# Layer 3's self-attention: value products of two neighbouring units taken together

## The chip, the cores and the metric

The kernel runs on one core of one Trainium2 chip. The metric is the device time of one execution in microseconds (us). The kernel before was run three times: median 3255.83 us, from 3252.84 to 3267.48 us.

## The reference

A decoder of four layers on an input of 2 x 1024 tokens with 256 features. Each layer is self-attention, cross-attention to a short context and a feed-forward block, each added to its input and normalised. The change is in layer 3's self-attention, which in the reference reads (16 heads of 16 features, causal):

```python
c_kv = x @ W_dkv.T
q = (x @ W_dq.T @ W_uq.T).reshape(B, T, nh, hs)
q_lat = einsum('bqhd,hdl->bhql', q, k_eff)
attn = einsum('bhql,bkl->bhqk', q_lat, c_kv) / sqrt(hs)
attn = softmax(where(causal, attn, -inf))
y = einsum('bhql,hld->bqhd', einsum('bhqk,bkl->bhql', attn, c_kv), v_eff)
x = layernorm(x + y)
```

## The kernel before

The program is a row of stages that run one after the other. One of them calls `packed_attention`, which is also used by other layers; layer 3's self-attention calls it under the name `l3a`.

**Steps and units.** Four heads are taken at once. Four turns of heads, two batches and two halves of 512 queries make 16 steps. A step on the first half of the queries has 4 units (a short step, numbers 0, 2, 4, ...), one on the second half has 8 (a long step, numbers 1, 3, ...). A unit is one block of 128 keys against 512, 384, 256 or 128 queries: the causal mask cuts the last four units of each step to 512 (masked in its first 128 columns), 384, 256 and 128.

**What one unit does.** *Scores* (L1047, with the mask product L1050): TensorE (PE) multiplies keys and queries of two heads into one of two pairs of PSUM banks, twice for the four heads. ScalarE (ACT) takes the exponential of each pair into `l3a_probs` (L1196), a ring of three buffers of weights. *Values* (L1076): PE multiplies the weights of the four heads, in fp32, each on 32 columns of the array, into bank 6, which collects all units of a step; extra columns of ones give the row sums. When the step's last values are in, ACT copies the bank out (L1155).

**Items.** Beside the units of step s, PE and VectorE (DVE) prepare step s+2: an item is one product of queries and keys (L1016) into one of three banks (`SA`), from which DVE takes the negative row maximum: L1221 for the unmasked ones (128x512), L1218 for the masked ones (128, 256, 384 or 512 wide). PE may be three items ahead of DVE (`maxed` at `a - NSA + 1`). A step's last item is the *turn* (L1024): the maxima are transposed, DVE splits them (L1229, L1231) and SP writes them beside the queries. The turn waits for all of the step's maxima. Another item is the *spread* (L1031): it waits for the inverse row sums of step s-2, which travel through two DMAs on POOL's queue, and DVE multiplies the output by it (L1235). In a short step the spread stands behind six items.

**What sets the order.** Each engine runs its instructions in the order written. `Plan.lay` deals the items out over the units by the columns that PE streams; PE's loop then writes, for each unit n: scores of unit n+1 for the first two heads, the items dealt there, scores for the other two heads, items, the values of unit n, items. The next lines set which values follow unit n, and how many buffers ACT may be ahead.

Of the kernel before, what the change touches and what calls it, by code (L numbers as in the profile page):

```python
# [28 lines left out]
P = 128  # L29
# [731 lines left out]
def packed_attention(k, name, plan, G, stack, q, kk, v_all, o_t, kv_of=1, q_pos=None, k_pos=None, gate=None, split=False, scratch=None, first=None):  # L761
# [15 lines left out]
    own_sums = dh < MR  # L777
# [9 lines left out]
    LEAD, INV, SPR = plan.lead, plan.invert_at, plan.spread_at  # L787
    pairs = not own_sums and G == 2
    SR = P // 4
    SLOTS = 5 if split else 4 if pairs else 3  # L790
    LAG = 2 if split else 0
    FULL = 3

# [31 lines left out]
    with Phase(k, name) as ph:  # L825
# [4 lines left out]
        in_scratch = FULL * G * QC  # L830
        probs = scratch[:, 0:in_scratch].rearrange("p (f g q) -> p f g q", g=G, q=QC) if split else ph.sb("probs", [P, SLOTS, G, QC])
        ph_hi, ph_lo = (ph.sb(n, [P, SLOTS, G, QC], F16) if split else None for n in ("p_hi", "p_lo"))
        v_hi, v_lo = (ph.sb(n, [P] + list(v_all.shape[1:]), F16) if split else None for n in ("v_hi", "v_lo"))
# [28 lines left out]
        with nc.Block() as block:  # L862
# [65 lines left out]
            def _(pool):  # L928
# [10 lines left out]
                if split:  # L939
                    pool.wait_ge(s_["v_upper"], 1)  # L940
                    pool.tensor_tensor(v_lo[:], v_all[:], v_hi[:], ALU.subtract).then_inc(s_["v_lower"], 1)
                    for n, (s, u) in enumerate(units):
                        w = QC - u.off
                        if not by_dve(n):
                            pool.wait_ge(s_["exps"], n + 1)
                            pool.tensor_tensor(ph_lo[:, n % SLOTS, :, 0:w], probs[:, n % FULL, :, 0:w], ph_hi[:, n % SLOTS, :, 0:w], ALU.subtract).then_inc(s_["low_pool"], 1)  # L946
                    return
# [9 lines left out]
                if paired:  # L957
                    for n in range(1, U, 2):
                        s, u = units[n]
                        d = u.off - units[n - 1][1].off  # L960
                        a_, b_ = probs[:, (n - 1) % SLOTS, :, :], probs[:, n % SLOTS, :, :]
                        w = QC - u.off
# [33 lines left out]
            def _(pe):  # L996
# [37 lines left out]
                def scores(n, pr):  # L1034
                    s, u = units[n]
                    st = steps[s]
                    slot = (s // 2) % LOADS
                    if u.first and pr == 0:
                        pe.wait_ge(m_ld[s % LEAD], 32 * (s // LEAD + 1))
                    w = QC - u.off  # L1040
                    x = n * PR + pr
                    if x >= 2:
                        pe.wait_ge(s_["exps"], x - 1)
                    for half in range(2):
                        p = 2 * pr + half
                        for d, r in enumerate(stack.rows):
                            ins = pe.matmul(SB[x % 2][:, half, 0:w], ks[slot][0:r, p if KH > 1 else 0, d, u.key:u.key + KR],  # L1047
                                            qs[slot][0:r, d, st.q0 // QC, p, u.off:QC], start=d == 0, stop=d == C - 1 and not u.masked)
                        if u.masked:
                            ins = pe.matmul(SB[x % 2][:, half, 0:P], k.ident_b[:], k.mask_t[:], start=False, stop=True)  # L1050
                    ins.then_inc(s_["b_done"], 1)

                def values(n):
                    s, u = units[n]
                    w = QC - u.off
                    if split:
                        pool_lows, dve_lows = lows(n)
                        pe.wait_ge(s_["low_pool"], pool_lows)
                        if dve_lows:
                            pe.wait_ge(s_["low_dve"], dve_lows)  # L1060
                        if n == 0:
                            pe.wait_ge(s_["v_lower"], 1)
                        if u.first and s:
                            pe.wait_ge(s_["evac"], EV * (s - 1) + 1)
                        terms = [(v_hi, ph_hi), (v_lo, ph_hi), (v_hi, ph_lo)]
                        for t, (v, p_part) in enumerate(terms):
                            for p, h in enumerate(steps[s].heads):
                                ins = pe.matmul(X[0][p * MR:(p + 1) * MR, u.off:QC], v[:, u.vb, (h // kv_of) * MR:(h // kv_of + 1) * MR], p_part[:, n % SLOTS, p, 0:w],
                                                start=u.first and t == 0, stop=u.last and t == 2)
                        return  # L1070
                    pe.wait_ge(s_["exps"], PR * (n + 1))
                    if u.first and s >= NX:
                        pe.wait_ge(s_["evac"], EV * (s - 1) + 1 if paired else EV * (s - NX + 1))
                    for p, h in enumerate(steps[s].heads):
                        v = v_all[:, u.vb, (h // kv_of) * MR:(h // kv_of + 1) * MR]
                        ins = pe.matmul(X[s % 2][p * MR:(p + 1) * MR, u.off:QC], v, probs[:, n % SLOTS, p, 0:w], start=u.first, stop=u.last)  # L1076
                    if own_sums or paired:
                        ins.then_inc(s_["values"], 1)

                def pair_totals(n):  # L1080
                    s, u = units[n - 1]
                    pe.wait_ge(s_["added"], adds[n // 2 + 1])
                    if n == 1:
                        pe.wait_ge(s_["cleared"], n_clear)
                    if u.first and s:
                        pe.wait_ge(s_["evac"], EV * s)
                    for p in range(G):
                        ins = pe.matmul(Y[p * SR:(p + 1) * SR, u.off:QC], ones[:], both[:, p, 0:QC - u.off], start=u.first, stop=units[n][1].last)  # L1088
                    ins.then_inc(s_["totaled"], 1)

                def totals(n):
                    s, u = units[n]
                    if n == 0:
                        pe.wait_ge(s_["cleared"], n_clear)
                    if split:
                        if u.first and s:
                            pe.wait_ge(s_["evac"], EV * s)
                        for half, p_part in enumerate((ph_hi, ph_lo)):
                            for p in range(G):
                                r0 = (half * G + p) * SR  # L1100
                                ins = pe.matmul(Y[r0:r0 + SR, u.off:QC], ones[:], p_part[:, n % SLOTS, p, 0:QC - u.off], start=u.first, stop=u.last)
                        ins.then_inc(s_["values"], 1)
                        return
                    n0 = plan.first_unit[s]
                    halves = parts_of(s)
                    if (n - n0) % halves < halves - 1:
                        return
                    for m in range(n - halves + 1, n + 1):
                        u, w = units[m][1], QC - units[m][1].off
                        half = (m - n0) % halves  # L1110
                        for p in range(G):
                            r0 = (half * G + p) * SR
                            ins = pe.matmul(Y[r0:r0 + SR, u.off:QC], ones[:], probs[:, m % SLOTS, p, 0:w], start=m - n0 < halves, stop=u.last or m + halves >= plan.first_unit[s + 1])
                        ins.then_inc(s_["values"], 1)
# [5 lines left out]
                for n in range(U):  # L1120
                    for pr in range(PR):
                        if n + 1 < U:
                            scores(n + 1, pr)
                        for a in beside[n][pr]:
                            item(a)
                    done = range(n, n + 1)
                    if split:
                        done = range(n - LAG - 1, n - LAG + 1) if n % 2 and n > LAG else ()
                    for m in done:
                        values(m)  # L1130
                    for a in beside[n][PR]:
                        item(a)
                    for m in done if not own_sums and not paired else ():
                        totals(m)
                    if paired and n % 2 == 0 and n:
                        pair_totals(n - 1)
                    for a in beside[n][PR + 1]:
                        item(a)
# [419 lines left out]
def l0_self_attention(k, x_in, x_out):  # L1558
# [7 lines left out]
    with ExitStack() as keep:  # L1566
# [222 lines left out]
        with nc.sbuf_tensor("l0_o_t", [P, EC, N], F32) as o_t:  # L1789
            packed_attention(k, "l0a", plan, 4, STACK_32, qt, kt, v_all, o_t, q_pos=q_pos, k_pos=k_pos, gate=gate, first=early)  # L1790
            project_columns(k, "l0o", o_t, EC, a["L0_attn_W_out"], x_in, pre=(a["L0_attn_out_ln_w"], a["L0_attn_out_ln_b"]))
# [3000 lines left out]
```

## Time and profile before

| | |
|---|---|
| three runs, median (lowest, highest) | 3255.83 us (3252.84, 3267.48) |
| span of the profiled execution | 3262.6 us |
| PE, DVE, ACT, POOL busy in the span | 2508.7, 1855.3, 1480.5, 996.1 us |
| the stage's exponentials (L1196 `l3a_probs`), 192 | 146.9 us |
| its masked maxima (L1218), 256 | 113.4 us |
| its items on PE (L1016), 384 | 116.1 us |
| its scores on PE (L1047), 384 | 103.1 us |

The profiled execution is one of its own, whose time is known as its span; it is 6.8 us longer than the median of the three runs. The page's fourth part, the chain that ended last, lies in the last stage, so the stage of the change is read from the views of its own stretch: busy time by window, the waits, and the timelines of PE and DVE. Busy times of engines overlap. PE's busy time contains its drains.

### The profile page before, as it was taken

The numbers are of one execution on the slowest core, as the hardware profiler recorded it, in microseconds if no ns is written. First come the engines' busy times: TensorE is split into PE (matmuls) and PEld (weight loads), VectorE is DVE, ScalarE is ACT, GpSimd is POOL, SyncE is SP. The second block draws the span as 40 slices with busy tenths as digits, with TensorE's granted clock in tenths as the row PEclk, the third lists the DMA queues.
The fourth block names the chain that finished last, engine by engine and source line by source line (L and its number), as shares of the span: only waits on it lengthen the run. The fifth ranks groups of instructions, "written<-read, shape, count | busy, mean of one in ns | idle before, by whom it ended". The sixth has DMA issues, their size and how long they took to land. (4 is left out here: it accounts for less than half of the span.)

```text
span 3262.6 us, 45065 instructions
## 1 busy us (share of the span) xinstructions
PE 2508.7 (77%) x15890; PEld 1399.0 (43%) x15890; DVE 1855.3 (57%) x5014; ACT 1480.5 (45%) x2984; POOL 996.1 (31%) x822
## 2 busy tenths in 40 slices
PE   6788885785667577888874669897776788859977
PEld 2323324564443233333352255564443333346666
DVE  6576655565645455555553558335432577656678
ACT  5334451453432156666641514224412355537876
POOL 1145561146347566666612300001101111101200
PEclk9889998897878789999986869997687799978989
DMA  3311101610444411111002210001000322114023
GB/s 112 94 43 42 42 2 36 229 54 19 125 154 101 108 47 46 35 41 46 17 15 67 34 39 1 10 4 30 14 1 33 74 28 28 16 48 123 1 78 104
DMA packets 186942, 174.52 MB, mean 53 GB/s; under 512 B 52777, under 2 KB 160042, under 8 KB 186462
## 3 DMA queue, kind: packets, MB, share of 16 engines
q1 hardware_dynamic: 172030, 153.84, 16.8%
q0 software_dynamic: 9408, 12.56, 2.5%
q10 hardware_dynamic: 5280, 5.24, 0.5%
q8 instruction: 127, 2.08, 0.3%
q14 instruction: 97, 0.79, 0.1%
HBM read 117.62 MB, written 57.40 MB: 54 GB/s over the span
## 5 line engine op out<-in xcount | busy, mean ns | idle before, releaser
L946 POOL TENSOR_TENSOR l1a_p_lo<-res,l1a_p_hi 128x1024 f16<-128x1024 f32 x192 | 311.9, 1643 | 177.2 <-ACT res L1187 177.2
L1196 ACT ACTIVATE l0a_probs<-ps 128x1024 f32<-128x1024 f32 (+1 forms) x192 | 145.5, 810 | 176.2 <-PE ps L1050 103.7
L1196 ACT ACTIVATE l3a_probs<-ps 128x1024 f32<-128x1024 f32 (+1 forms) x192 | 146.9, 809 | 143.3 <-PE ps L1050 116.2
L1186 ACT ACTIVATE l1a_p_hi<-ps 128x1024 f16<-128x1024 f32 x192 | 157.8, 822 | 110.9 <-PE ps L1050 82.8
L1047 PE MATMUL ps<-l1a_qs,l1a_ks 128*128 128x512 f16 (+3 forms) x768 | 167.7, 333 | 31.6 <-ACT res L1187 31.6
L1016 PE MATMUL ps<-l1a_ks,l1a_qs 128*128 128x512 f16 (+3 forms) x384 | 122.2, 347 | 78.7 <-DVE l1a_nmax L1221 33.0
L1218 DVE CUSTOM_DVE_ANT_0 l1a_masked<-ps,l1a_wide_mask 128x128 bf16<-128x128 f32 (+3 forms) x256 | 118.0, 490 | 103.1 <-PE ps L1016 100.9
L971 POOL TENSOR_TENSOR l0a_both<-l0a_probs 128x768 f32<-128x768 f32 (+2 forms) x96 | 154.7, 1633 | 46.3 <-PE ps L1088 46.0
L1187 ACT ACTIVATE res<-ps 128x1024 f32<-128x1024 f32 x192 | 158.1, 823 | 0.0
L1050 PE MATMUL ps<-mask_t,ident_b 128*128 128x128 bf16 x768 | 157.5, 225 | 0.0
L1218 DVE CUSTOM_DVE_ANT_0 l0a_masked<-ps,l0a_wide_mask 128x128 bf16<-128x128 f32 (+3 forms) x256 | 116.5, 489 | 68.0 <-PE ps L1016 67.3
L3043 PE MATMUL ps<-x_m,x_x 128*128 128x462 f16 (+1 forms) x672 | 137.9, 354 | 10.5 <-PEq L111 10.1
L1016 PE MATMUL ps<-l0a_ks,l0a_qs 102*128 102x512 f16 (+3 forms) x384 | 121.6, 353 | 28.4 <-DVE l0a_nmax L1218 19.8
L1218 DVE CUSTOM_DVE_ANT_0 l3a_masked<-ps,l3a_wide_mask 128x128 bf16<-128x128 f32 (+3 forms) x256 | 113.4, 488 | 34.9 <-PE ps L1016 34.0
L1016 PE MATMUL ps<-l3a_ks,l3a_qs 126*128 126x512 f16 (+3 forms) x384 | 116.1, 361 | 9.4 <-DVE l3a_nmax L1218 6.2
L1221 DVE TENSOR_REDUCE l1a_nmax<-ps 128x1 f32<-128x512 f32 x128 | 83.9, 686 | 42.2 <-PE ps L1016 41.6
L1047 PE MATMUL ps<-l3a_qs,l3a_ks 128*128 128x512 f16 (+3 forms) x384 | 103.1, 341 | 0.9 <-ACT l3a_probs L1196 0.7
L1047 PEld LDWEIGHTS ps<-l1a_qs,l1a_ks 128*128 128x128 f16 x768 | 63.4, 99 | 94.1 <-ACT res L1187 33.8
L1016 PEld LDWEIGHTS ps<-l0a_ks,l0a_qs 102*128 102x128 f16 x384 | 32.9, 97 | 157.7 <-DVE l0a_nmax L1218 77.1
L1016 PEld LDWEIGHTS ps<-l1a_ks,l1a_qs 128*128 128x128 f16 x384 | 35.6, 98 | 149.8 <-DVE l1a_nmax L1221 47.6
L1047 PE MATMUL ps<-l0a_qs,l0a_ks 104*128 104x512 f16 (+3 forms) x384 | 98.8, 331 | 1.1 <-ACT l0a_probs L1196 0.7
L3043 PEld LDWEIGHTS ps<-x_m,x_x 128*128 128x128 f16 x672 | 69.6, 104 | 58.5 <-issue 15.8
(749 smaller groups left out, 6453.7 us busy)
## 6 DMA issues: line engine op xcount, KB each, us to landing
f_wf<-in_L_ffn_w_dram SPq DMA_DIRECT2D x16, 1024.0 KB
f_slots<-x0a_zeros SPq DMA_DIRECT2D x32, 256.0 KB, 3.4
f_xe<-f_slots SPq DMA_DIRECT2D x32, 256.0 KB, 3.0
f_ys<-f_y SPq DMA_DIRECT2D x32, 256.0 KB
l1a_qs<-l_q_h SPq DMA_DIRECT2D x64, 128.0 KB
d_wall<-in_L_ffn_W_dram SPq DMA_DIRECT2D x3, 2112.0 KB
l0a_qs<-l_q_h SPq DMA_DIRECT2D x32, 128.0 KB
l0a_ks<-l_k_h SPq DMA_DIRECT2D x16, 256.0 KB
```

What stands on the lines that cost most here:

```text
L946: pool.tensor_tensor(ph_lo[:, n % SLOTS, :, 0:w], probs[:, n % FULL, :, 0:w], ph_hi[:, n % SLOTS, :, 0:w], ALU.subtract).then_inc(s_["low_ ...
L971: pool.tensor_tensor(both[:, heads, d:d + w], a_[:, heads, d:d + w], b_[:, heads, 0:w], ALU.add).then_inc(s_["added"], 1)
L1016: ins = pe.matmul(sa[:, col:col + f.w], qs[slot][0:stack.max_rows, 0, st.q0 // QC, f.p, q0:q0 + P], ks[slot][0:stack.max_rows, f.p if KH > ...
L1047: ins = pe.matmul(SB[x % 2][:, half, 0:w], ks[slot][0:r, p if KH > 1 else 0, d, u.key:u.key + KR], qs[slot][0:r, d, st.q0 // QC, p, u.off: ...
L1050: ins = pe.matmul(SB[x % 2][:, half, 0:P], k.ident_b[:], k.mask_t[:], start=False, stop=True)
L1186: act.activation(ph_hi[:, n % SLOTS, :, 0:w], SB[n % 2][:, :, 0:w], ACT.Exp)
L1187: act.activation(probs[:, n % FULL, :, 0:w], SB[n % 2][:, :, 0:w], ACT.Exp).then_inc(s_["exps"], 1)
L1196: act.activation(probs[0:KR, n % SLOTS, 2 * pr:2 * pr + 2, 0:w], SB[x % 2][:, :, 0:w], ACT.Exp).then_inc(s_["exps"], 1)
L1218: dve.tensor_tensor_reduce(out=masked[:, a % NSA, 0:f.w], in0=src, in1=wide_mask[:, QC - f.w:QC], scale=-1.0, scalar=3e38, op0=ALU.add, op ...
L1221: dve.tensor_reduce(high, src, AX.X, ALU.max, negate=True).then_inc(s_["maxed"], 1)
L3043: ins = pe.matmul(S[q % RING][:, 0:w], xs[x][:, d, t * P:(t + 1) * P], ms[m][:, d, i, c0:c0 + w], start=n == 0, stop=n == len(steps) - 1)
```

## The change

For attention whose sums come with the values and whose keys are whole blocks of 128 (`own_sums` and `key_rows == P`, which holds for `l3a` alone), the ring of weights has four buffers, and the values are written behind every second unit only: nothing behind an even unit, those of units n-1 and n behind an odd unit n. Every step has an even number of units, so a pair never crosses a step. Number and shape of all instructions stay the same, and DVE, ACT, POOL and SP keep their orders.

```diff
     pairs = not own_sums and G == 2
     SR = P // 4
-    SLOTS = 5 if split else 4 if pairs else 3
+    two = own_sums and plan.key_rows == P
+    SLOTS = 5 if split else 4 if pairs or two else 3
...
                         for a in beside[n][pr]:
                             item(a)
-                    done = range(n, n + 1)
+                    done = range(n, n + 1) if not two else range(n - 1, n + 1) if n % 2 else ()
                     if split:
```

PE at the start of a long step, from the values behind the turn on. Before (`ps<-l3a_probs` are values, `ps<-l3a_ks` items, `ps<-l3a_qs` scores):

```order
L1076 MATMUL ps<-l3a_probs,l_v_all 32x128 x4
L1047 MATMUL ps<-l3a_qs,l3a_ks 128x512 x2
L1016 MATMUL ps<-l3a_ks,l3a_qs 128x512
L1047 MATMUL ps<-l3a_qs,l3a_ks 128x512 x2
L1016 MATMUL ps<-l3a_ks,l3a_qs 128x512 x2
L1076 MATMUL ps<-l3a_probs,l_v_all 32x512 x4
L1016 MATMUL ps<-l3a_ks,l3a_qs 128x512 x2
L1047 MATMUL ps<-l3a_qs,l3a_ks 128x512 x2
L1016 MATMUL ps<-l3a_ks,l3a_qs 128x512 x2
L1047 MATMUL ps<-l3a_qs,l3a_ks 128x512 x2
L1016 MATMUL ps<-l3a_ks,l3a_qs 128x512
L1076 MATMUL ps<-l3a_probs,l_v_all 32x512 x4
```

PE at the same place in the changed kernel:

```order
L1077 MATMUL ps<-l3a_probs,l_v_all 32x256 x4
L1077 MATMUL ps<-l3a_probs,l_v_all 32x128 x4
L1048 MATMUL ps<-l3a_qs,l3a_ks 128x512 x2
L1017 MATMUL ps<-l3a_ks,l3a_qs 128x512
L1048 MATMUL ps<-l3a_qs,l3a_ks 128x512 x2
L1017 MATMUL ps<-l3a_ks,l3a_qs 128x512 x4
L1048 MATMUL ps<-l3a_qs,l3a_ks 128x512 x2
L1017 MATMUL ps<-l3a_ks,l3a_qs 128x512 x2
L1048 MATMUL ps<-l3a_qs,l3a_ks 128x512 x2
L1017 MATMUL ps<-l3a_ks,l3a_qs 128x512
L1077 MATMUL ps<-l3a_probs,l_v_all 32x512 x8
```

The 256-wide values of the step before have moved behind the turn, and the first two 512-wide values stand together behind the eighth item instead of behind the third and the eighth.

PE in a short step, up to the spread (`ps<-l3a_r_row`). Before:

```order
L1016 MATMUL ps<-l3a_ks,l3a_qs 128x384
L1076 MATMUL ps<-l3a_probs,l_v_all 32x512 x4
L1016 MATMUL ps<-l3a_ks,l3a_qs 128x512
L1016 MATMUL ps<-l3a_ks,l3a_qs 128x128
L1016 MATMUL ps<-l3a_ks,l3a_qs 128x256
L1031 MATMUL ps<-l3a_r_row,l3a_spread 128x512
```

PE there in the changed kernel:

```order
L1017 MATMUL ps<-l3a_ks,l3a_qs 128x384
L1017 MATMUL ps<-l3a_ks,l3a_qs 128x512
L1017 MATMUL ps<-l3a_ks,l3a_qs 128x128
L1017 MATMUL ps<-l3a_ks,l3a_qs 128x256
L1032 MATMUL ps<-l3a_r_row,l3a_spread 128x512
```

The 512-wide values have moved from ahead of the spread to the pair behind the scores and the item that follow it.

## Rows read from the trace of the kernel before

**Rows 1.** Windows: stretch, length, busy PE, PEld, DVE, ACT, POOL, clock, DMA share, GB/s.

```profile
2589.30:2872.00 282.70, 242.07 (x1775) 95.51 (x1775) 196.33 (x661) 155.21 (x208) 32.94 (x48) 0.93 0.18 21
2676.00:2688.50 12.50, 12.50 (x79) 3.83 (x79) 11.75 (x24) 7.99 (x10) 2.06 (x3) 1.00 0.05 2
2688.50:2697.70 9.20, 8.46 (x84) 4.15 (x81) 7.12 (x33) 5.52 (x10) 0.00 (x0) 1.00 0.01 3
```

**Rows 2.** DVE's timeline in a long step: start, length, engine, line, operation, idle before.

```profile
2677.38 1.94 DVE L1221 TENSOR_REDUCE l3a_nmax<-ps 128x1 f32<-128x512 f32 x3
2679.57 6.23 DVE L1221 TENSOR_REDUCE l3a_nmax<-ps 128x1 f32<-128x512 f32 x10 [0.24 <-PE ps L1016]
...
2688.87 0.42 DVE L1218 CUSTOM_DVE_ANT_0 l3a_masked<-ps,l3a_wide_mask 128x256 bf16<-128x256 f32 x1 [0.32 <-PE ps L1016]
...
2689.22 0.55 DVE L1218 CUSTOM_DVE_ANT_0 l3a_masked<-ps,l3a_wide_mask 128x384 bf16<-128x384 f32 x1
...
2689.70 0.69 DVE L1218 CUSTOM_DVE_ANT_0 l3a_masked<-ps,l3a_wide_mask 128x512 bf16<-128x512 f32 x1
...
2690.31 0.28 DVE L1218 CUSTOM_DVE_ANT_0 l3a_masked<-ps,l3a_wide_mask 128x128 bf16<-128x128 f32 x1
...
2690.52 0.42 DVE L1218 CUSTOM_DVE_ANT_0 l3a_masked<-ps,l3a_wide_mask 128x256 bf16<-128x256 f32 x1
```

**Rows 3.** Waits in the stage: who waited for whom, total us, times, longest.

```profile
PE ps L1031 <- DMA l3a_r_row<-l3a_r_parts: 17.1, 6, 3.5
```

**Rows 4.** PE's timeline around one group of values.

```profile
2684.13 0.38 PE L1016 MATMUL ps<-l3a_ks,l3a_qs 126*128 126x512 f16 x1
2684.44 1.07 PE L1076 MATMUL ps<-l3a_probs,l_v_all 128*32 128x512 f32 x8
2685.43 0.39 PE L1031 MATMUL ps<-l3a_r_row,l3a_spread 128*128 128x512 f16 x1
```

**Rows 5.** PE's timeline in layer 0: values, then another product on 32 columns.

```profile
482.48 1.06 PE L1076 MATMUL ps<-l0a_probs,l_v_all 128*32 128x512 f32 x8
483.34 0.64 PE L1088 MATMUL ps<-l0a_both,l0a_ones 128*32 128x256 f32 x8
```

**Rows 6.** PE's timeline in the same long step, from turn to turn.

```profile
2675.96 0.28 PE L1024 MATMUL ps<-ident,l3a_nmax 128*16 128x128 f32 x1 [0.79 <-DVE l3a_nmax L1218]
...
2676.97 0.38 PE L1016 MATMUL ps<-l3a_ks,l3a_qs 126*128 126x512 f16 x1
...
2688.55 0.66 PE L1016 MATMUL ps<-l3a_ks,l3a_qs 126*128 126x256 f16 x3
...
2694.22 0.64 PE L1076 MATMUL ps<-l3a_probs,l_v_all 128*32 128x256 f32 x8
2694.79 0.34 PE L1016 MATMUL ps<-l3a_ks,l3a_qs 126*128 126x128 f16 x2
...
2697.69 0.27 PE L1024 MATMUL ps<-ident,l3a_nmax 128*16 128x128 f32 x1 [0.74 <-DVE l3a_nmax L1225]
```

**Rows 7.** PE's timeline: turns and spreads of two short steps, numbers 4 and 12.

```profile
2660.43 0.27 PE L1024 MATMUL ps<-ident,l3a_nmax 128*16 128x128 f32 x1 [0.74 <-DVE l3a_nmax L1225]
...
2666.75 0.58 PE L1031 MATMUL ps<-l3a_r_row,l3a_spread 128*128 128x512 f16 x1 [3.35 <-DMA l3a_r_row<-l3a_r_parts]
...
2807.88 0.27 PE L1024 MATMUL ps<-ident,l3a_nmax 128*16 128x128 f32 x1 [0.73 <-DVE l3a_nmax L1225]
...
2813.23 0.38 PE L1031 MATMUL ps<-l3a_r_row,l3a_spread 128*128 128x512 f16 x1 [2.39 <-DMA l3a_r_row<-l3a_r_parts]
...
2820.13 0.28 PE L1024 MATMUL ps<-ident,l3a_nmax 128*16 128x128 f32 x1 [0.79 <-DVE l3a_nmax L1218]
```

**Rows 8.** Windows behind those two spreads, columns as in rows 1.

```profile
2667.00:2672.00 5.00, 5.00 (x30) 2.54 (x28) 2.31 (x8) 1.42 (x3) 0.00 (x0) 0.50 1.02 126
...
2814.00:2819.00 5.00, 4.63 (x42) 1.92 (x39) 4.04 (x18) 2.60 (x5) 0.00 (x0) 1.00 0.00 0
```

**Rows 9.** ACT's timeline at the start of the last long step.

```profile
2851.00 3.91 ACT L1196 ACTIVATE l3a_probs<-ps 128x1024 f32<-128x1024 f32 x4
```

## The prediction

> **What bounds the kernel now.** I went from the page to the stage's windows, then to the timelines of DVE and PE within one long step, then to the waits. The stage from its first long list of scores to its last spread is 282.7 us of a span of 3262.6 us: PE is busy 242.07, DVE 196.33, ACT 155.21 [rows 1]. Read as a mean, PE looks like the bound, and anything taken off it is a gain. The halves of a long step say otherwise. In the first half (the unmasked items) PE shows 12.50 of 12.50 us, but DVE has 11.75 of the same 12.50 [rows 1]: its reductions follow one another at (6.23 - 0.685) / 9 = 0.616 us, with one gap of 0.24 us [rows 2], and PE, three banks ahead at most, is led by them. The reader is to see two engines that are both full, with DVE setting the pace. In the second half (the masked items) PE is busy 8.46 of 9.20 and DVE 7.12 [rows 1]: there PE leads. In a short step PE stops at the spread for a DMA, 17.1 us in six waits [rows 3], of which one is 3.35 us [rows 7].
>
> **The change part by part.**
>
> *The fourth buffer* costs nothing and gives nothing by itself: ACT's unit n needs the values of unit n-4, and these stand in PE's queue ahead of the scores of unit n that ACT waits for anyway. It only makes the later values possible.
>
> *Fewer changes between scores and values.* 512 columns at the full clock of 2.4 GHz are 0.213 us; ahead of values the item takes 2684.44 - 2684.13 = 0.31, so 0.10 goes in. The group itself takes 2685.43 - 2684.44 = 0.99 to the next full-width product [rows 4], but only 483.34 - 482.48 = 0.86 if a product on 32 columns follows [rows 5], so 0.13 goes out. Together 0.23 us per group; 96 groups become 48, 48 x 0.23 = 11.0 us of PE's time. The Trainium skill (TensorEngine Tiling (Array Packing), Key Properties) has the rule for it: changing the tiling mode drains TensorE, changing the tile does not. The trace agrees, 0.23 us a group; a sum by that rule alone would be 11.0 us faster. Whether PE's time is the time is the question.
>
> *Long step, first half.* I count from its turn (2675.96), full clock. Before: the first item starts at 1.01 [rows 6], DVE's first reduction at 1.42 [rows 2], the first 256-wide masked item reaches DVE at 2688.87, that is 12.91 [rows 2]. An item is seen by DVE 0.22 us after its columns have streamed (2688.87 - 2688.55 - 0.107). After: the 256-wide values (0.43 streamed, 0.03 between groups) now stand behind the turn, so the first item starts at 1.47 and is seen at 1.47 + 0.43 = 1.90. Eight reductions end at 1.90 + 8 x 0.616 = 6.83. The eighth item may start once the bank of the fifth is free, just after the sixth reduction begins: 1.90 + 5 x 0.616 + 0.10 = 5.08. Behind it comes the pair, 0.31 + 0.86 + 0.99 = 2.16, so the ninth item starts at 7.24 and is seen at 7.67: DVE is dry for 0.84 us, where one group (0.99) fitted into the items it still held. The next eight reductions and the spread's product take 9 x 0.616, to 13.21, the 128-wide item 0.21 more. PE: the fifteenth item leaves at 7.67 + 5 x 0.616 + 0.08 = 10.83; two items of 0.21 and two rounds of masked 512-wide scores of 0.53 later the seventeenth, 128 wide, leaves at 12.31; then 0.15 + 0.86 + 0.99 brings the 256-wide item to 14.31, seen at 14.64. Against 12.91: 1.73 us lost, because PE holds back items for longer than three of them keep DVE busy.
>
> *Long step, second half.* Before it takes 2697.69 - 2688.55 = 9.14 us [rows 6]. On PE the 256-wide values (0.10 + 2694.79 - 2694.22 = 0.67) leave the path, because they now stand between the last item and the turn, where PE waited 0.74 anyway [rows 6], and the 512- and 384-wide ones save 0.23: 0.90 less. But the 512-384 pair takes about 1.76 us, and by masked items at 0.35, 0.48, 0.61 and 0.21 us [rows 2] DVE has only 0.35 to 0.9 us in hand when it starts; it falls dry for about 1.4 us and PE then waits for maxima and exponentials. Walked item by item, the half takes 8.9 us instead of 9.14. Net of a long step 1.73 - 0.2 = +1.5 us, seven such steps: +10.5 us. The ends of this term: -7 x (0.90 + 0.23) = -8 if DVE's gaps are absorbed in full, 7 x (1.73 + 0.84) = +18 if the second half loses a gap of 0.84 as well and gives nothing back.
>
> *Short steps.* Turn to spread is 2666.75 - 2660.43 = 6.32 us [rows 7], set by DMAs that start from the turn; it stays. The 512-wide values (1.1 with their drains) leave it, so the wait grows from 3.35 to some 4.4 us, and they come back behind the spread. There the pair 512-384 (1.95) replaces 384 (0.88) and 256 (0.67 moves past the turn): +0.2 on PE; DVE, dry during the pair, adds up to 0.35. I take +0.35, six times: +2.1.
>
> *The clock.* After the wait of 3.35 us the granted clock is 0.50, the lower level of 1.2 GHz, after one of 2.39 us it stays 1.00, 2.4 GHz [rows 7, 8]. The short step with the drop lasts 2675.96 - 2660.43 = 15.53, the one without 12.25; 0.96 of that is the wait, 2.3 the clock. Step 12's wait grows to 3.5, past one that dropped: +2.3 with a chance of one half, +1.2. Since the waits that already drop the clock get longer, I bound the five others between -3 and +8 together and take 0. The Trainium skill (TensorE: Matmul & The Clock Gate, HAM oscillation) says that an idle stretch between bursts sends the PE back to the lower rate and that the next burst pays; the trace agrees in these two steps, and by that rule the change is worse the longer the spread is waited for.
>
> *First and last steps.* The first loses some 0.3 in the same way. In the last long step there are no items, but ACT works without a break (four exponentials in 3.91 us [rows 9]) and PE only has two pairs of score banks ahead of it; a pair of 1.85 leaves it dry about once for 1 us, twice in the step, of which 0.3 comes back: +1.6. Ends 0 and +3.
>
> Sum: 10.5 + 2.1 + 1.2 + 0.3 + 1.6 = +15.7 us. In the profiled execution that is 3262.6 + 15.7 = 3278.3. It lies 6.8 above the median of the runs; on the median 3255.83 + 15.7 = 3271.5 us.
>
> **The rivals.**
>
> *A, faster: the drains are what counts.* If three items in flight, or a shorter follow-on group than I take, carry DVE over a pair, PE's 11.0 us come off, and 7 x 0.43 more by the values that hide in front of the turn: -14, 3241.8 us. For it speaks PE's share of 242 in 282.7 [rows 1]; against it, that a pair with the item ahead and the way back to DVE (0.31 + 0.86 + 0.99 + 0.43 = 2.59) is longer than three reductions (1.85). It decides where a pair is shorter than what DVE holds.
>
> *B, half given back.* The first halves lose 1.73, but the second halves stay led by PE (-0.90): 7 x 0.83 = +5.8, and the rest near 0: 3262 us. For it speaks DVE's 7.12 of 9.20 there [rows 1]; against it, that a masked pair falls on few items.
>
> *C, the clock as well.* If the low clock behind each of six spreads lasts on average 3.4 us longer, half of that is lost, 6 x 1.7 = 10.2: 3281.7 us. For it speaks that the wait grows and that PE runs less densely behind it; against it, that in step 4 the low level behind the spread made only those 2.3 of 15.53 us.
>
> **How the numbers follow.** Forecast 0.50, A 0.10, B 0.22, C 0.18. A measurement of this kernel can tell about 0.5% from no change, 16.3 us. The forecast lies just under that, with its own range from +8 to +23, so that some 0.23 of its 0.50 is slower by over 0.5% and 0.27 within. C is slower (0.18). B is within (0.22), A within at 0.07 and faster at 0.03, since -14 is not quite 0.5%. Faster 0.03, within 0.56, slower 0.41. The range from 3247 to 3284 leaves out half of A and a third of C, and some of both ends of the forecast.
>
> **What would show it.** Right: DVE's timeline in a long step has two gaps of 0.8 to 1.3 us where one of 0.24 stood, and another in the second half; long steps last about 23.2 us from turn to turn instead of 21.73; the wait of the spread in short steps is over 4 us and the short steps are little longer; PE's wait at the turn of a long step falls from 0.74 to about 0.3; step 12 shows a clock of 0.50. A group in a pair follows the other after 0.86 to 0.89 us. Wrong: long steps of 21 us or less, with DVE's reductions unbroken, would say that the buffers carry a pair and that the drains decide; long steps as forecast with a clock of 0.50 for most of the short ones would say that I priced the clock too low.

## The result, and the profile after

The changed kernel takes 3273.57 us (median of 10 runs, 3268.64 to 3284.52), the kernel before 3256.70 on the same chip (10 runs, 3252.53 to 3267.48): ratio 1.0051, 95% interval [1.0039, 1.0064], 16.9 us slower; the forecast was +15.7.

In the profiled executions the stage, from the second turn to the last spread, went from 2871.36 - 2589.33 = 282.0 us to 2873.55 - 2572.88 = 300.7: +18.6. The span grew by 4.2 only, since the unchanged layers ahead brought that turn 16.5 us earlier in this execution; over all traces read here it came anywhere between 2573 and 2589. So below, the stage and its steps are compared, not spans. Windows of the stage and of the two halves of a long step, columns as in [rows 1] (the halves are cut just ahead of the first 256-wide masked item, as there):

```profile
2572.88:2874.10 301.22, 249.00 (x1775) 100.83 (x1775) 192.60 (x660) 155.62 (x208) 32.82 (x48) 0.93 0.17 20
2662.48:2676.80 14.32, 13.33 (x87) 4.42 (x87) 11.68 (x24) 8.49 (x10) 2.05 (x3) 1.00 0.05 2
2676.80:2685.95 9.15, 8.53 (x83) 4.39 (x80) 6.90 (x31) 5.21 (x9) 0.00 (x0) 1.00 0.01 3
```

DVE's timeline in that long step (start, length, line, idle before), against [rows 2]:

```profile
2664.34 4.93 DVE L1222 TENSOR_REDUCE l3a_nmax<-ps 128x1 f32<-128x512 f32 x8 [0.37 <-PE ps L1017]
2670.19 3.08 DVE L1222 TENSOR_REDUCE l3a_nmax<-ps 128x1 f32<-128x512 f32 x5 [0.92 <-PE ps L1017]
...
2677.20 0.42 DVE L1219 CUSTOM_DVE_ANT_0 l3a_masked<-ps,l3a_wide_mask 128x256 bf16<-128x256 f32 x1 [1.32 <-PE ps L1017]
...
2682.20 0.56 DVE L1219 CUSTOM_DVE_ANT_0 l3a_masked<-ps,l3a_wide_mask 128x384 bf16<-128x384 f32 x1 [1.28 <-PE ps L1017]
```

The three gaps stand at the three long pairs; 0.84, about 1.2 and 1.4 were forecast. Now PE in the same step, against [rows 4, 6]:

```profile
2662.48 0.28 PE L1025 MATMUL ps<-ident,l3a_nmax 128*16 128x128 f32 x1 [0.79 <-DVE l3a_nmax L1219]
2662.69 0.86 PE L1077 MATMUL ps<-l3a_probs,l_v_all 128*32 128x256 f32 x16
...
2664.58 0.90 PE L1017 MATMUL ps<-l3a_ks,l3a_qs 126*128 126x512 f16 x3
2665.74 0.39 PE L1017 MATMUL ps<-l3a_ks,l3a_qs 126*128 126x512 f16 x1 [0.26 <-DVE l3a_nmax L1222]
...
2667.91 1.92 PE L1077 MATMUL ps<-l3a_probs,l_v_all 128*32 128x512 f32 x16
2669.76 0.61 PE L1017 MATMUL ps<-l3a_ks,l3a_qs 126*128 126x512 f16 x2
...
2672.14 0.39 PE L1032 MATMUL ps<-l3a_r_row,l3a_spread 128*128 128x512 f16 x1 [0.15 <-DVE l3a_nmax L1222]
2672.73 0.39 PE L1017 MATMUL ps<-l3a_ks,l3a_qs 126*128 126x512 f16 x1 [0.21 <-DVE l3a_nmax L1222]
2673.33 0.39 PE L1017 MATMUL ps<-l3a_ks,l3a_qs 126*128 126x512 f16 x1 [0.21 <-DVE l3a_nmax L1222]
...
2676.87 0.66 PE L1017 MATMUL ps<-l3a_ks,l3a_qs 126*128 126x256 f16 x3
...
2684.79 0.86 PE L1077 MATMUL ps<-l3a_probs,l_v_all 128*32 128x256 f32 x16
2685.95 0.27 PE L1025 MATMUL ps<-ident,l3a_nmax 128*16 128x128 f32 x1 [0.30 <-DVE l3a_nmax L1226]
```

A pair takes 2669.76 - 2667.91 = 1.85, as forecast; the turn waits 0.30 instead of 0.74, as forecast; the step is 23.47 us instead of 21.73. From the turn to the first 256-wide masked item it is 2676.87 - 2662.48 = 14.39, forecast 14.31, and from there to the next turn 9.08, forecast 8.9; before, these were 12.59 and 9.14. The prediction's walk let PE wait for banks and maxima, but gave these stops no size of their own (here 0.26, 0.15, 0.21, 0.21; six in the step, 1.17 us, where the kernel before showed none between its turns). Most of them stand where items, or the spread, followed values before and now follow other items. They cost more than the bracket shows: the item at 2672.73 is followed by the next after 0.60 us, where an item that nothing holds up takes 0.22.

| part of the stage | before | after | difference | forecast |
|---|---|---|---|---|
| first step (0) | 12.6 | 12.6 | 0.0 | +0.3 |
| seven long steps (1 to 13) | 151.8 | 163.8 | +12.0 | +10.5 |
| short steps 2 to 12 | 88.1 | 92.4 | +4.3 | +3.3 |
| last turn to last spread | 29.5 | 31.8 | +2.3 | +1.6 |

The short steps did not do it as forecast. The wait of the spread, which was to grow from 3.35 to 4.4 [rows 7], is as before: in steps 2 to 12 it is 18.6 us in six waits against 19.4, read off the timelines ([rows 3] leave out step 2 and have step 14). The row of the whole stage, where 0.3 in step 14 and 6.9 behind all items come on top, and a short step:

```profile
PE ps L1032 <- DMA l3a_r_row<-l3a_r_parts: 25.7, 8, 6.9
```

```profile
2647.78 0.27 PE L1025 MATMUL ps<-ident,l3a_nmax 128*16 128x128 f32 x1 [0.30 <-DVE l3a_nmax L1226]
...
2649.53 0.57 PE L1017 MATMUL ps<-l3a_ks,l3a_qs 126*128 126x512 f16 x2 [0.27 <-DVE l3a_nmax L1219]
2650.35 0.28 PE L1017 MATMUL ps<-l3a_ks,l3a_qs 126*128 126x256 f16 x1 [0.25 <-DVE l3a_nmax L1219]
2653.52 0.59 PE L1032 MATMUL ps<-l3a_r_row,l3a_spread 128*128 128x512 f16 x1 [2.89 <-DMA l3a_r_row<-l3a_r_parts]
```

The 512-wide values left the stretch ahead of the spread, but PE now waits there for DVE (0.27, 0.25) in their place. It stands ready for the spread 2653.52 - 2.89 - 2647.78 = 2.85 us behind the turn; before it was 2.97, so 0.1 us was gained and not 1.1. In steps 2, 6 and 8, with the same time at the low clock before and after, the short step is longer by 0.42, 0.56 and 0.56.

### The profile page after: what moved, and what is told of

Its sections match the earlier page's. It is cut to its first block and busy times, and to the rows that moved or that the text cites. A ratio compares the mean times of both kernels' runs of the same rounds, so it can differ in the third digit from the quotient of the medians.

```text
span 3266.8 us, 45064 instructions
## 1 busy us (share of the span) xinstructions
PE 2501.4 (77%) x15890; PEld 1400.9 (43%) x15890; DVE 1852.0 (57%) x5014; ACT 1479.9 (45%) x2984; POOL 995.5 (30%) x822
## 5 line engine op out<-in xcount | busy, mean ns | idle before, releaser
L994 POOL DMA_DIRECT2D l3a_r_row<-l3a_r_parts x32 | 21.9, 687 | 241.8 <-DVE l3a_r_parts L1250 241.8
```

## The experiments

Times are against the kernel before, run in the same sitting. That kernel alone ranged from 3233.6 to 3267.5 us over these sittings, so verdicts rest on steps in the trace, which repeat to 0.01 us in long steps. Each kernel has one trace. A short step depends on how long the clock is at 1.2 GHz behind the spread's wait: step 4 of the kernel before took 15.53 us, with a mean granted clock of 0.78; the same order of PE took 14.37 at 0.88 in the first experiment, and step 12 took 12.25 and 13.83. Rows (length of the step, busy PE, PEld, DVE, ACT, POOL, clock, DMA share, GB/s), first of the kernel before, then of that with the buffer alone:

```profile
2660.43:2675.96 15.53, 11.18 (x70) 4.83 (x71) 8.86 (x38) 5.94 (x10) 2.06 (x3) 0.78 0.54 72
2807.88:2820.13 12.25, 8.69 (x70) 3.84 (x70) 8.77 (x38) 5.75 (x10) 2.06 (x3) 1.00 0.06 5
```

```profile
2659.39:2673.76 14.37, 10.10 (x71) 4.30 (x71) 8.77 (x38) 5.84 (x10) 2.06 (x3) 0.88 0.60 77
2806.25:2820.08 13.83, 10.26 (x70) 4.29 (x70) 8.78 (x38) 5.84 (x10) 2.06 (x3) 0.88 0.06 5
```

**1. The buffer alone.**

```diff
-                    done = range(n - 1, n + 1) if n % 2 else ()
+                    done = range(n, n + 1)
```

> The kernel before with the fourth buffer of weights alone; the values stay behind every unit. Theory (the pair of values is longer than three items in flight feed VectorE): no change, first turn to last spread of the stage 282.0 us as before (300.7 in the changed kernel), time within 3 us of the kernel before. Rival (the fourth buffer itself costs or gains, by its place or by exponentials that run further ahead): a part of the 18.6 us shows here, 5 us or more, or the stage becomes shorter by up to 3 us.

Measured: ratio 1.0008 [0.9992, 1.0023]; long steps 21.73 us; stage 283.9, the 1.9 more all in short steps, where the time at the low clock differs as just shown. The buffer by itself changes no long step.

**2. Pairs in the short steps alone** (`s_of` is the step of unit n and `lead` the step's first unit, here and in the next two).

```diff
...
+                    pair = two and (s_of % 2 == 0)
+                    done = range(n, n + 1) if not pair else range(n - 1, n + 1) if n % 2 else ()
```

> The fourth buffer, and pairs in the steps of four units alone. Theory: the steps of eight units stay at 21.73 us each; the steps of four units take their 4.3 us more, half of it the lower clock in step 12; stage 286 to 287 us, time about 4 us above the kernel before. Rival (every pair costs the same, whatever VectorE has in flight: 18.6 us over 46 pairs, 0.40 each): 16 pairs, 6.5 us. Rival (the buffer costs): the loss is the same with pairs in either kind of step.

Measured: ratio 1.0021 [1.0006, 1.0035], stage 288.3. The long steps became 22.17, against the expectation: the 256-wide values of the short step's last pair stand behind the turn and belong to the next interval, +0.43. The short steps 2 to 12 take 91.4 us together, against 88.1. Tail 29.4, unchanged.

**3. Pairs in the long steps alone.** Edit as before, with `s_of % 2 == 1`.

> The fourth buffer, and pairs in the steps of eight units alone. Theory: steps of eight units 23.47 us each as in the changed kernel, steps of four units as in the kernel before, and most of the tail's 2.3 us: stage 282.0 + 12.0 + 2.0 = 296 us, time about 14 us above the kernel before. Rival (every pair costs the same 0.40): 30 to 32 pairs, 12.5 us, spread evenly over a step's four pairs. Rival (interplay of both kinds of step): the losses of this run and of the one with pairs in the short steps do not add up to 18.6.

Measured: ratio 1.0017 [1.0002, 1.0032], stage 290.6. Long steps 23.04: the 1.74 of the changed kernel are 1.31 by its own pairs and 0.43 by the values that cross the turn, and in the long step they add up exactly. The tail has its 31.8 from here. The stage is 5.4 short of expectation: the long steps lack the crossing (3.0 in seven), and the short steps came out lower (84.8 us against 88.1), with 17 us at 1.2 GHz in them in place of 27 (from their mean clocks), though their own order is that of before; the first step and the tail took 0.9 more than assumed. For the same reason the losses of the stages in (2) and (3), 6.3 and 8.6, do not add up to 18.6.

**4. The last pair of each long step alone.** Edit as before, with `s_of % 2 == 1 and n - lead >= 6`.

> The fourth buffer, and in each step of eight units one pair alone, the last (256 and 128 columns), whose matmuls take about 0.9 us together. Theory: this pair is shorter than the 1.85 us that three items in flight give VectorE, so VectorE does not run dry, and PE's wait for the turn (0.74 us before, 0.30 after) hides the values moved to it: steps of eight units 21.3 to 21.7 us, stage 279 to 282, time 0 to 3 us below the kernel before. Rival (a pair costs 0.40 whatever its length): +3 us. Rival (fewer switches between the kinds of matmul count): each pair saves one way in and out, 0.23 us, also where VectorE is the pace: -1.8 us at least.

Measured: ratio 0.9993 [0.9976, 1.0011]; long steps 21.45 us, 0.28 less than before, tail 29.5. The stage is 276.9, below the expected 279 to 282 and 5.2 below the kernel before; 2.0 of that are the long steps, the rest short steps (84.2 us against 88.1) that ran less at the low clock. So this pair gains in the long step, and the other three of the step cost 1.31 + 0.28 = 1.59. PE's wait at the turn fell from 0.74 to 0.30 here too: the values moved there cost nothing.

**5. The items of the odd unit between its two values.**

```diff
                     for m in done:
+                        if two and m == n:
+                            for a in beside[n][PR]:
+                                item(a)
                         values(m)
-                    for a in beside[n][PR]:
+                    for a in beside[n][PR] if not (two and n % 2) else ():
```

> The changed kernel's pairs (both kinds of step, fourth buffer), but behind each odd unit's scores the items that stood behind the pair go between its two values, so the two groups are two switches again. Measured so far, turn to turn of a step of eight units: 21.73 us before, 23.47 changed, 22.17 with pairs in the short steps alone, 23.04 in the long steps alone. Theory (VectorE runs dry behind two groups of values in a row): with items in between the step returns to 21.7 to 22.2 us, the last stretch (last turn to last spread) from 31.78 to 29.5 to 30, time within 4 us of the kernel before. Rival (it is the later place of the even unit's values, or the exponentials and weights that they hold, not their standing together): the step stays at 23 us or more.

Measured: ratio 1.0076 [1.0053, 1.0098], long steps 23.87, stage 304.4, tail 32.7. My theory missed: the two groups are separated, and the step is 0.40 longer than with pairs. The items in between are missing behind the second group, so DVE gets several short gaps for each long one and is dry as long as before.

**6. and 7. VectorE's share halved**, in the order of before and in the changed one. The kernel leaves half of the columns out of each maximum; the masked form's output and mask are cut to the same width.

```diff
+                        h = f.w // 2 if two else f.w
+                        src = sa[:, 0:h] if two else src
...
```

> The kernel before, where VectorE takes each maximum of layer 3's self-attention over half of the item's columns (the other half is left out of the maximum). This takes VectorE away as the pace of the steps of eight units. It is the base for the run of the changed order with the same cut: both theories expect the step of eight units to fall below 21.73 us, to about 19 to 20 (PE's own work), where PE waits for no maximum.

> The changed kernel with the same cut (each maximum over half of the item's columns). Theory (pairing costs because VectorE, which sets the pace, runs dry; for PE alone each pair saves one way in and out, 0.23 us): with VectorE fast, the step of eight units is 0 to 0.9 us shorter than in the uncut order with the same cut, where the full kernels differ by +1.74. Rival (pairing costs PE itself, by a wait for the weights, for the exponentials or for the accumulators): the step stays 1 us or more longer than in the other order.

Measured: long steps 21.28 and 21.68 (ratios 0.9983 [0.9968, 0.9998] and 0.9986 [0.9972, 1.0000]). The windows of the long step of each:

```profile
2701.45:2722.73 21.28, 20.81 (x158) 8.26 (x159) 12.66 (x55) 13.71 (x18) 2.05 (x3) 1.00 0.04 3
```

```profile
2701.46:2723.14 21.68, 21.10 (x166) 8.88 (x167) 12.61 (x55) 13.75 (x18) 2.06 (x3) 1.00 0.04 3
```

Two readings. In the order of before, DVE's 6 us less [rows 1] bring the step down by 0.45, not to the 19 to 20 expected: PE alone is busy 20.8. The half up to the first 256-wide masked item, where DVE was to set the pace, falls by only 0.19 (2713.85 - 2701.45 = 12.40 against 12.59). And pairing costs +0.40 here instead of +1.74. PE's rows show what it is made of, those of (6) first, then of (7):

```profile
2713.85 0.66 PE L1017 MATMUL ps<-l3a_ks,l3a_qs 126*128 126x256 f16 x3
```

```profile
2703.55 1.29 PE L1017 MATMUL ps<-l3a_ks,l3a_qs 126*128 126x512 f16 x4
2704.68 0.60 PE L1048 MATMUL ps<-l3a_qs,l3a_ks 128*128 128x512 f16 x2
...
2710.33 0.85 PE L1017 MATMUL ps<-l3a_ks,l3a_qs 126*128 126x512 f16 x2
2711.01 0.38 PE L1048 MATMUL ps<-l3a_qs,l3a_ks 128*128 128x512 f16 x1
...
2716.74 0.22 PE L1017 MATMUL ps<-l3a_ks,l3a_qs 126*128 126x128 f16 x1
2717.10 0.28 PE L1048 MATMUL ps<-l3a_qs,l3a_ks 128*128 128x256 f16 x1
...
2720.12 0.33 PE L1017 MATMUL ps<-l3a_ks,l3a_qs 126*128 126x128 f16 x2
2720.69 0.38 PE L1048 MATMUL ps<-l3a_qs,l3a_ks 128*128 128x512 f16 x1 [0.23 <-ACT l3a_probs L1197]
```

The four 512-wide items take 2704.68 - 2703.55 = 1.13 us instead of 4 x 0.22, and the two behind the spread 0.68 instead of 0.44: PE still stops for a bank, 0.25 each time, too short for the view to name it. Ahead of scores, which need ACT to have emptied a pair of banks, it loses 0.30 and 0.41 in the rows shown and 0.14 at a third place. So the saving of the four switches (0.92) is there, and the 0.43 that cross the turn are won back in front of the next one (the turn's wait falls from 0.47 to 0.04); but some 0.50 goes to stops for DVE and 0.85 to stops for ACT, which together is +0.4. Without the crossing, the pairs' cost fell from 1.31 to about nothing: PE's stops did not go, they shrank to what the switches and the turn's wait give back.

**8. Late values, but apart.**

```diff
                         for a in beside[n][pr]:
                             item(a)
+                        if two and n % 2 and pr == 0:
+                            values(n - 1)
...
-                    done = range(n - 1, n + 1) if n % 2 else ()
+                    done = range(n, n + 1) if n % 2 else ()
```

> The changed kernel's fourth buffer and late values, but not together: an even unit's values stand in the middle of the next unit's scores, one score group and an item or two ahead of the odd unit's own, so that VectorE gets items in between. Nothing of an item's place is moved, unlike in the run with the items between the two values (23.87 us a step), where the stretch behind the second values lost its item. Theory (two groups of values in a row starve VectorE): the step of eight units is at 21.7 to 22.2 us (21.73 before, 23.47 changed), the tail at 29.5 to 30. Rival (the even unit's values cost by standing later, through the exponentials and the weights): the step stays at 23 us or more.

Measured: ratio 1.0107 [1.0071, 1.0143], long steps 24.39, stage 312.7, tail 31.3. The theory fell a second time. Standing together is not what costs; in the long step PE stops at the same six places as in the changed kernel and by the same amounts, three of them here:

```profile
2680.94 0.39 PE L1017 MATMUL ps<-l3a_ks,l3a_qs 126*128 126x512 f16 x1 [0.26 <-DVE l3a_nmax L1224]
...
2688.18 0.39 PE L1017 MATMUL ps<-l3a_ks,l3a_qs 126*128 126x512 f16 x1 [0.21 <-DVE l3a_nmax L1224]
2688.77 0.39 PE L1017 MATMUL ps<-l3a_ks,l3a_qs 126*128 126x512 f16 x1 [0.21 <-DVE l3a_nmax L1224]
```

Most are even units' items, which have lost the values that kept PE busy while DVE emptied a bank. Behind the late values DVE still runs dry, 5.00 us in the step. Without the pairs' saving, the late place costs 24.39 - 21.73 = 2.66 a step. The 0.92 more than in the changed kernel is what four switches cost at 0.23: here the 256-wide values do not cross the turn (0.43 less), but the turn waits 0.74 again instead of 0.30.

**9. to 11. A later spread**, with the last pair (9), in the kernel before (10) and with all pairs (11). `late` is set for this stage; fewer than 20 items is a short step.

```diff
-                at = len(todo) * 2 // 5
+                at = len(todo) * 7 // 10 if self.late and len(todo) < 20 else len(todo) * 2 // 5
```

> The last pair alone in the steps of eight units (21.45 us a step, against 21.73), and the spread of the short steps put behind seven tenths of the items instead of two fifths. Theory (in the short steps PE stands 2.4 to 3.5 us for the spread's row while it could take items, and the clock then falls to 1.2 GHz for 3.4 or 6.8 us, where a step without the low clock took 12.3 to 13.2 us and one with it 14.2 to 15.7): waits under 1 us each, no low clock behind them, short steps about 11 us, stage 277 - 6 x 3 = about 259 us, time 15 to 25 us below the kernel before. Rival (the row's chain starts later with the items and the wait only moves): waits stay above 2 us, gain under 6 us.

> The kernel before with the spread of the short steps behind seven tenths of the items instead of two fifths; nothing else. Theory: the gain of the run that had this with the last pair came from the spread; short steps 10.2 to 10.7 us without a low clock, steps of eight units 21.73 us, stage 256 to 257 us (254.4 with the last pair too, 282.0 before), time about 2 us above that run, 3230 to 3237. Rival (the late spread needs the last pair's shorter steps to escape the wait): waits of 1 us or more and a low clock in some steps, stage 262 or more.

> The changed kernel with the same late spread: no wait for the row and no low clock are left in the middle of the stage, so its difference to the run with the late spread alone is the pairs by themselves. Theory: steps of eight units 23.47 us (+1.74), short steps 0.4 to 0.6 us longer (as in step 12: 12.25 to 12.74 at full clock, 13.8 to 14.4 with one spell of low clock), tail +2.3; together 16 to 19 us more than the run with the late spread alone, stage 272 to 275. Rival (part of the cost was the clock and the wait of the spread): 13 us or less. Rival (short steps, now short of a wait, absorb the values moved into them): short steps equal.

Measured: 3231.4 us with the last pair, ratio 0.991 [0.988, 0.994]; 3231.3 in the kernel before, 0.9933 [0.9911, 0.9954]; 3238.4 with all pairs, 0.9963 [0.9941, 0.9985]. Stages 254.4, 260.4 and 269.3 us. The first two are 24 and 21 us below the kernel before, and some 42 below the median of the changed one, which is of another sitting. A short step and the long one behind it, of 9, then step 12 of 10 and of 11:

```profile
2648.96:2659.59 10.63, 8.70 (x71) 3.84 (x71) 8.73 (x38) 5.75 (x10) 2.06 (x3) 1.00 0.69 100
2659.59:2681.04 21.45, 21.02 (x158) 8.14 (x159) 18.79 (x55) 13.58 (x19) 2.05 (x3) 1.00 0.05 5
```

```profile
2780.56:2790.71 10.15, 8.54 (x70) 3.83 (x70) 8.63 (x38) 5.74 (x10) 2.05 (x3) 1.00 0.08 6
```

```profile
2783.69:2793.81 10.12, 8.25 (x63) 3.86 (x63) 8.45 (x38) 5.66 (x10) 2.05 (x3) 1.00 0.08 6
```

The short step has lost its wait and its low clock at once, and 12 to 15.7 us became 10.2 to 10.7. In 10 one step kept a wait of 1.75 us and 3.4 us of low clock (13.33 us), the rival's case in one step of six; it makes half of the 6 us between 9 and 10. Between 10 and 11 the long steps differ by +1.73, as expected, but the short ones, 4 to 12, by -0.35 on average (10.17 against 10.52). Step 12, where PE does not wait for the row in either, is equal within 0.03; elsewhere 10 still waits 0.1 to 0.5 for it, and 11 does so in step 6 alone, 0.27. There PE reaches the spread some 0.45 later (6.31 us behind the turn in step 12, against 5.86). So both rivals of the third expectation hold, short steps that are equal and a total of 13 us or less: the pairs cost 8.9 us of stage and not 16 to 19; without the one slow step of 10 it is 12.

**12. The plan made anew for pairs**, on top of 11: the cost of the values goes where they stand.

```diff
-(n, PR, 4 * w)
+(n, PR, 4 * (w if not self.late else 0 if n % 2 == 0 else w + QC - self.units[n - 1][1].off))
```

> Pairs and late spread as in the run before (steps of eight units 23.47 us, short steps 10.1), but the plan that deals out the items over the units now counts the values where they really stand: none behind an even unit, both behind an odd one. Items move from the even units, where PE was found to wait for VectorE's banks (0.15 to 0.26 us shown, six times a step), to behind the pair. The run with the even unit's values half a unit later, without pairs, was slower still (24.39 us), so standing together is not what costs. Theory 1 (the items' plan was not made anew; what costs is that items and values no longer alternate as the plan meant): with the new plan the step returns to 21.5 to 22.2 us, stage 256 to 259. Theory 2 (any bunching costs, since three banks bridge only 1.85 us: VectorE runs dry during the pair, and PE then waits in the row of four or five items behind it): the step stays at 23 us or more, stage 266 to 275, with fewer waits of PE in the even units and new ones behind the pair.

Measured: 3270.1 us, ratio 1.0054 [1.0037, 1.0071]; long steps 25.79, stage 297.8. Theory 2, by more than it said. PE and DVE around a pair:

```profile
2684.07 1.92 PE L1078 MATMUL ps<-l3a_probs,l_v_all 128*32 128x512 f32 x16
2685.93 0.56 PE L1018 MATMUL ps<-l3a_ks,l3a_qs 126*128 126x512 f16 x3
2687.11 0.59 PE L1018 MATMUL ps<-l3a_ks,l3a_qs 126*128 126x384 f16 x2 [0.62 <-DVE l3a_nmax L1223]
```

```profile
2683.97 1.29 DVE L1223 TENSOR_REDUCE l3a_nmax<-ps 128x1 f32<-128x512 f32 x2
2686.36 0.69 DVE L1223 TENSOR_REDUCE l3a_nmax<-ps 128x1 f32<-128x512 f32 x1 [1.10 <-PE ps L1018]
```

DVE is dry for 1.10 us during the pair, and right behind it PE stops for 0.62 in the row of items: both engines wait for each other within 3 us. Not all of the step's 4.06 us over the kernel before is this: PE also stops three times for ACT here, 0.95 us together, and its wait at the turn is 1.09.

All orders side by side, step 5 of each trace (DVE dry is the sum of its waits for items of over 0.15 us; a step's length less this column is 19.2 to 19.6 us in all six, so the column tells where the length went, not why):

| kernel | long step | DVE dry | PE's stops for DVE between turns |
|---|---|---|---|
| last pair only (4) | 21.46 | 1.94 | none |
| before | 21.73 | 2.13 | none |
| items between (5) | 23.87 | 4.25 | 4, to 0.26 |
| changed | 23.47 | 4.29 | 6, to 0.26 |
| late, apart (8) | 24.39 | 5.00 | 6, to 0.26 |
| plan anew (12) | 25.78 | 6.50 | 5, to 0.63 |

## Why the prediction was right, and where not

- *Direction, size and place* were right: +15.7 forecast, +16.9 measured on the median and +18.6 of stage in the traces, two thirds in the long steps. The buffer's zero (1), the 0.23 us per pair in PE's rows, the wait of the turn, the gaps of DVE and a clock of 0.50 in step 12 (mean 0.88, 3.4 us of the step) stood as said.
- *Long step.* 23.2 forecast, 23.47 measured. The walk counted DVE's gaps, and 0.43 for the values behind the turn, which (2) and (3) show apart. Its first half was right to 0.1 us; the second is 9.08 instead of 8.9. PE's account of step 5, from the starts in its rows (an estimate): 0.92 less for four switches, 0.43 more for the values that crossed, 0.44 less wait at the turn, and 2.7 more in and behind the rows of items, some 2.3 of it stops for DVE and 0.3 for ACT; together about the +1.74.
- *"DVE setting the pace"* was wrong for the order of before. With half of DVE's work its first half fell by 0.19 and the step by 0.45 only (6): PE needs 20.8 of 21.7, DVE 18.9 [rows 1], and PE shows no stop for DVE between the turns. DVE becomes the limit only behind a pair and in the rows of items. I read the loss so: two nearly full engines with three banks between them lose their alternation. That fits (5), (7), (8) and (12); the number of banks was not varied.
- *"PE holds back items for longer than three of them keep DVE busy"* was right for the pair, but as the cause too narrow. Apart (5, 8) it is worse, and dealing the items out by the new cost (12) is worst. The even units' items need the values among them just as much.
- *Short steps: the step "the wait grows from 3.35 to some 4.4 us" failed.* None of the six grew by over 0.13 (they are 2.5 to 3.4): I took the values off PE without asking who would be late next, and DVE was. The +4.3 came from the pair behind the spread, 0.4 to 0.6 a step, and from the clock, 31 us at 1.2 GHz instead of 27. That it came near +3.3 is in part luck: with short steps in the order of before, steps 2 to 12 together took 84.2 to 89.4 us in four traces.
- *The clock.* Step 12 did drop, +2.1, of which 0.49 is the pair (12.74 at full clock in 2), though its wait grew to 2.52 and not to 3.5. And the kernel with the buffer alone, whose PE order is that of before, dropped there too (13.83), without a longer wait: the reason I gave is not shown, and the state of that step is a matter of the single run. Rival C, priced at 10 us, did not come: 27 us at 1.2 GHz in the short steps before, 31 after.
- *Tail.* +2.3 against +1.6: in the last long step PE waits for ACT eight times, 3.28 us, where the kernel before shows two such waits, 0.70 together.
- *Rivals A and B.* A lived on three items carrying DVE over a pair. That is so only for the shortest pair (4: -0.28 a step). B wanted the second halves 0.90 shorter; they are 9.08 us against 9.14.

What stays open: whether a fourth bank for the items would carry DVE over a pair, which no run tried, and how much of the difference in a single short step is order and how much clock.

## What to carry to other kernels

Where two nearly full engines pass work through a few banks, count for each stretch between two hand-overs what both do in it; work that one engine does in between is the other's time to empty a bank, and moving it away cost on both sides of the move here. Saved switches (0.92 a step) were worth less than that (2.66); the one group taken together without loss stood in front of a point where its engine waits anyway (4). Before trimming a full engine, look for its longest named wait: here the waits for the spread's row, 19 us and the low clock behind them, went by one number in the plan: 21.6 us of stage in the kernel before (282.0 to 260.4) and 31.3 in the changed one (300.7 to 269.3).

## What the runs showed of the hardware that was not expected

Behind the wait for the spread's row PE often ran at 1.2 GHz (clock 0.50). The ten traces with the early spread have 60 short steps 2 to 12 with waits of 2.4 to 4.2 us: 55 had the low clock, for 3.4 or 6.8 us, and 5 had not, and the same order gave different ones in different traces. In (9) to (12) no low clock showed in steps 4 to 12, where PE waited at most 0.52 us for the row. In step 2 of (10) and of (12) it did, for 3.4 us, at waits of 1.75 and 1.03 us:

```profile
2616.08:2629.41 13.33, 10.15 (x71) 4.27 (x71) 8.81 (x38) 5.81 (x10) 2.05 (x3) 0.87 0.50 82
```

```profile
2621.31:2635.19 13.88, 10.94 (x78) 4.88 (x79) 8.61 (x38) 6.05 (x9) 2.05 (x3) 0.88 0.48 79
```

The low clock made a short step 1.5 to 3 us longer, and the total of the stage uncertain by as much as most of the edits here were worth.
